# A recommender head on one core: the gathers of table rows are paced by TensorE's progress

### What is the reference?

```python
users, items = interactions[:, 0], interactions[:, 1]      # 2048 pairs
x = concat([users_emb_w[users], items_emb_w[items]])        # 2048 x 64
h = relu(x @ w1.T + b1)                                     # 2048 x 128
h = relu(h @ w2.T + b2)                                     # 2048 x 128
cross = one_hot(items, 1250)
y = sigmoid(concat([cross, h]) @ w_head.T + b_head)         # 2048 x 1250
```

### What was edited?

From tile 4 on, POOL issues the item gather of tile t only once PE has transposed tile t-4, and the user gather of tile t only once layer 1 of tile t-4 is done. The wait for the rows of t-4 stays.

```diff
+AHEAD = 4
...
                 if t >= IN_FLIGHT:
                     pool.wait_ge(s_rows[t - IN_FLIGHT], 32)
+                if t >= AHEAD:
+                    pool.wait_ge(s_xT, t - AHEAD + 1)
                 at = t * ROW
                 nc.gpsimd.indirect_dma_start(
                     out=rows[:, at + UD:at + ROW], out_offset=None, in_=item_rows,
                     in_offset=bass.IndirectOffsetOnAxis(ap=idx[:, 2 * t + 1:2 * t + 2], axis=0),
                 ).then_inc(s_rows[t], 16)
+                if t >= AHEAD:
+                    pool.wait_ge(s_l1, t - AHEAD + 1)
                 nc.gpsimd.indirect_dma_start(
                     out=rows[:, at:at + UD], out_offset=None, in_=user_rows,
                     in_offset=bass.IndirectOffsetOnAxis(ap=idx[:, 2 * t:2 * t + 1], axis=0),
                 ).then_inc(s_rows[t], 16)
```

### What did one profiled run look like?

The page is one execution under the profiler, slowest core; times in us unless marked ns, Lnnn a source line. Parts: engine busy times, 40 slices in busy tenths (PEclk is TensorE's granted clock), DMA queues, the critical chain, the costliest instruction groups (busy, mean ns, idle before and its releaser), DMA issues.

```text
span 94.9 us, 915 instructions
## 1 busy us (share of the span) xinstructions
PE 61.6 (65%) x284; PEld 48.0 (51%) x284; DVE 42.7 (45%) x111; ACT 40.4 (43%) x91; POOL 31.3 (33%) x38
## 2 busy tenths in 40 slices
PE   3998942900650003900049999999999999999910
PEld 2442622700530003600048888888888888878800
DVE  5427330200400300000071667887878887879730
ACT  0546121220000003000052587787787787789850
POOL 2677787777777777770000000000000000000000
PEclk9999999588555555596555699999999999999999
DMA  0799898989989999898104144755664624676893
GB/s 9 218 342 314 251 279 251 262 219 371 301 240 282 275 282 279 314 257 295 60 8 176 59 190 156 272 216 201 270 248 187 240 81 192 274 314 249 324 348 114
DMA packets 8368, 21.86 MB, mean 230 GB/s; under 512 B 1580, under 2 KB 2476, under 8 KB 8364
## 3 DMA queue, kind: packets, MB, share of 16 engines
q0 software_dynamic: 2816, 10.77, 37.2%
q1 hardware_dynamic: 4972, 10.29, 28.4%
q10 hardware_dynamic: 576, 0.76, 2.6%
HBM read 11.56 MB, written 10.24 MB: 230 GB/s over the span
## 4 chain that ended last, share of the span: by engine, by line
PE 46%; another core or an unknown queue 35%; ACT 6%; DMA 4%; DVE 3%; issue 2%; ACTq 1%; DVEq 0%
PE acc L358 32%; DMA w_hid_f<-w_hiddenT 4%; PE ps_h L354 3%; ACT rows L308 2%; PE ps_x L338 2%; PE ps_h L350 2%; PE ps_h L349 2%; DVE w_hid_lo L211 1%; PE acc L386 1%; ACT h2T_hi L298 1%; PE acc L391 1%; PE acc L389 1%; PE acc L388 1%; PE acc L354 1%
## 5 line engine op out<-in xcount | busy, mean ns | idle before, releaser
L242 DVE TENSOR_TENSOR rows<-acc,rows 128x625 f32<-128x625 f32 (+2 forms) x35 | 25.9, 749 | 13.4 <-remote 9.3
L308 ACT ACTIVATE rows<-rows 128x625 f32<-128x625 f32 (+2 forms) x35 | 23.3, 677 | 0.9 <-DVE rows L242 0.8
L179 POOL DMA_INDIRECT rows<-item_rows,idx x16 | 15.3, 959 | 6.0 <-issue 4.6
L225 DVE CAST embT<-ps_x 128x128 fp32r<-128x128 f32 x16 | 4.7, 292 | 27.7 <-remote 21.7
L183 POOL DMA_INDIRECT rows<-user_rows,idx x16 | 15.2, 951 | 4.9 <-issue 4.9
L294 ACT ACTIVATE h1T<-ps_h,b_sb 128x128 f32<-128x128 f32 x16 | 5.9, 368 | 25.5 <-remote 20.0
L349 PE MATMUL ps_h<-embT,w1T_hi 128*128 128x128 f32 x16 | 4.3, 270 | 15.4 <-ACT h2T_f L303 8.5
L354 PE MATMUL ps_h<-h1T,w2T_sb 128*128 128x128 f32 x30 | 6.8, 312 | 11.5 <-ACT h1T L294 11.5
L298 ACT ACTIVATE h2T_hi<-ps_h,b_sb 128x128 fp32r<-128x128 f32 x15 | 5.5, 367 | 19.3 <-remote 12.8
L349 PEld LDWEIGHTS ps_h<-embT,w1T_hi 128*128 128x128 f32 x16 | 3.2, 200 | 17.1 <-DVE embT L225 15.0
L358 PE MATMUL acc<-w_hid_hi,h2T_lo 128*128 128x512 f32 (+1 forms) x39 | 11.7, 413 | 0.0
(11 more groups left out here) (39 smaller groups left out, 58.6 us busy)
## 6 DMA issues: line engine op xcount, KB each, us to landing
probs<-rows SPq DMA_DIRECT2D x20, 312.5 KB
probs<-rows SPq DMA_DIRECT2D x3, 625.0 KB
probs<-rows SPq DMA_DIRECT2D x6, 256.0 KB
w_hid_f<-w_hiddenT ACTq DMA_DIRECT2D x1, 625.0 KB
rows<-item_rows,idx POOLq DMA_INDIRECT x16
rows<-user_rows,idx POOLq DMA_INDIRECT x16
probs<-rows SPq DMA_DIRECT2D x2, 113.0 KB
probs<-rows ACTq DMA_DIRECT2D x1, 113.0 KB
```

What stands on the lines that cost most here:

```text
L179: nc.gpsimd.indirect_dma_start(out=rows[:, at + UD:at + ROW], out_offset=None, in_=item_rows, in_offset=bass.IndirectOffsetOnAxis(ap=idx[: ...
L225: nc.vector.tensor_copy(embT[:], ps_x[:, 0:P]).then_inc(s_embT, 1)
L242: nc.vector.tensor_tensor(logits(t, c, n), acc[t % SLOTS][:, c:c + n], logits(t, c, n), ALU.add).then_inc(s_sum, 1)
L308: nc.scalar.activation(logits(t, c, n), logits(t, c, n), ACT.Sigmoid).then_inc(s_prob, 1)
```

### How fast was the old version?

| What | Value |
|---|---|
| device time, median of 3 | 96.23 us (95.9 to 97.02) |
| time of the profiled execution | 96.66 us |
| its span in the profile | 94.9 us |
| PE busy | 61.6 us (65%) |
| DVE busy | 42.7 us (45%) |
| ACT busy | 40.4 us (43%) |
| POOL busy | 31.3 us (33%) |
| moved by DMA | 21.86 MB, mean 230 GB/s |
| queue of the gathers (q0) | 10.77 MB, 37.2% of the span of 16 engines |
| queue q1 | 10.29 MB, 28.4% of the span of 16 engines |

### Faster or slower?

The kernel now needs 24.6% less time.

The changed kernel takes 72.92 us (median of 10 runs, 71.5 to 73.81), the kernel before 96.37 us beside it (median of 10). The ratio is 0.7545, with a 95% interval of 0.7433 to 0.7657: about a quarter less time. The ratio is taken from the fast runs of both kernels, so it is not quite that of the two medians. The profiled execution of the changed kernel took 72.36 us, and its span is 70.2 us against 94.9.

A forecast was written before the change was run, and what follows sets the result against it. It took compute engines to be held up through saturated DMA engines, with transfers bounding the changed kernel: 72 to 81 us from about 3 us on, so 75 to 84, middle 80, plus 4 for hold-ups: 84 us, range 76 to 95.

The forecast's parts named there:

- Most of the 30 us from 18 to 48: The stretch where gathers run and PE, DVE and ACT hardly work; most of its 30 us was to go.
- the transfers as the new floor: Whole kernel after the change: 21.86 MB at 269 to 305 GB/s takes 72 to 81 us, ending at 75 to 84.
- The cause that it named: From 18 to 48 us: compute engines held up by something travelling through the saturated DMA engines, probably their own instructions.
- the 4 us for hold-ups that stay: While gathers and stores fill the DMA engines together, some hold-ups stay; 4 us added to the middle, 80.
- The way to the other side: Hold-ups of 5.7 us for each second of 13 tiles, clock at 0.50: about 103 us; slower by over 1% 0.12.

### Why was the prediction right and wrong?

**The main cause.** The kernel before issued its 32 gathers one every 1.25 us without a break, and while it did, the increments of TensorE's semaphores (the counters that tell the other engines that a matmul is done) arrived up to 12 us late, so ScalarE and VectorE stood with their operands ready until 48 us. The waits put breaks into the run: the first comes after 12 gathers, and the hold-ups of microseconds end at 20 us. That how closely the gathers follow one another does it, with no tie to TensorE, is shown by a kernel with no wait on TensorE, in which GpSimd only does a 0.43 us memset ahead of each gather: one gather every 1.55 us, no late increment, 71.9 us against 95.91 for the kernel before (ratio 0.748), as much as the change itself gives (0.7545). The equal times are in part chance: that kernel has no late increments, but its VectorE waits 13.7 us in all for rows that come later.

**Direction, right; size, too small.** The prediction was 84 us, 76 to 95; measured 72.92. It forecast 12 us less, and 23.5 came off. It said that gathers and head run one after the other before the change and overlap after it, that at about 19 us GpSimd stops, and that within some 3 us the engines go on. GpSimd's last gather before its stop ended at 17.82 us and VectorE resumed at 19.88. It had GpSimd wait for layer 1 of tile 2; what stopped it was the item gather's wait for the transpose of tile 2. Most of the 30 us from 18 to 48 were to go; 24.3 went.

**The step that failed: the transfers as the new floor.** The prediction divided 21.86 MB by the 269 to 305 GB/s of the saturated stretches, which gave 72 to 81 us and, from 3 us on, an end at 75 to 84. Those stretches hold almost nothing but gathers, and a DMA share of 0.93 with gathers alone is not the rate of gathers and stores together: that was 405 GB/s from 36 to 60 us. At 405 GB/s the 21.86 MB would need 54 us and end at about 57, well before the 70.2 us of the span. What sets the time in its place is TensorE: the chain that ends last is its work for 79% of the span, and from 24 to 65 us it is nearly always busy. The Trainium skill, page "DMA: Bandwidth & Descriptors", section "Where 436 GB/s comes from", puts the ceiling of the ports at 435 GB/s; the 405 to 412 GB/s of this kernel's fullest windows lie just under it. The same section says that between HBM and SBUF a limit of about 358 GB/s per core binds; the windows here, with one core running, lie above that, and the measurement decides.

**The cause that it named failed too, and with it the 4 us for hold-ups that stay.** The prediction held that something that travels through the saturated DMA engines, probably the engines' own instructions, held them up. No run bears that out. With half the bytes of the gathers the DMA engines were half idle and the hold-up stayed (96.92 us; it ended at 47.84 us, where it had ended at 47.95). It read the end of the hold-up as about when the gathers had drained, but their last packet ended at 46.10 us with all bytes and at 44.28 with half. Nor were the DMA engines saturated to the end: from 40.3 to 47.9 us of the kernel before their share was 0.59, while TensorE, VectorE and ScalarE did nothing. With plain loads from SyncE in place of the gathers the DMA engines were full at 1.04 and TensorE was busy 30.00 of 30.00 us. The before trace records only four packets of instructions in the span, the first at 57.6 us, after all the hold-ups. Hold-ups did stay once gathers and stores overlapped, but small: increments 0.2 to 1.0 us late between 32 and 51 us. From the copy of tile 3's transpose to the end it is 46.5 us, against 44.7 with the plain loads, which puts what the small ones cost at some 2 us, as an estimate, and not 4. The Trainium skill, page "SBUF — State Buffer", section "Who interferes with whom", says that DMA never contends with a compute engine; the plain loads agree. The same section says "PE and ACT never wait on anyone", of SBUF's ports; the measurement decides that a kernel can't build on this for semaphores, since here TensorE's increments came 12 us late beside GpSimd's gathers.

**The way to the other side** was a hold-up with every batch that overlaps a store, with the clock at 0.50, 103 us. Its terms don't give that figure by themselves: half of 13 tiles at 5.7 us are 37 us, and the base that they are added to isn't named. It didn't come: after 24 us the granted clock was 1.00 (2.4 GHz) up to 60 us, where the stretch from 24 to 31 us before had 0.50 (1.2 GHz) after TensorE had stood idle for 5.4 us.

**What the two waits do.** The item wait alone gave 73.33 us. The number of tiles ahead matters: 8 instead of 4 took 82.17 us, 9.25 us more; 21 gathers instead of 12 went out unbroken, and the hold-up of microseconds ended at 32.5 us instead of 19.9. Waiting for landings two tiles back instead, with no wait on TensorE, gave 76.41 us.

**What stays open.** What path TensorE's increments share with GpSimd's gathers is not seen in any trace. A plain load issued by GpSimd wasn't tried, so it may be the indices or the engine that issues. That the matmuls' results were ready when the increments were not is argued from TensorE going on with the next matmuls, since the profile models the ends of matmuls. A gather every 1.45 us still left increments 1.5 to 3.1 us late, and where between 1.45 and 1.55 the last lateness goes is not known.

### What carries over to other kernels?

When several engines stand with their operands ready and the releaser is unnamed, compare the end of the producer's instruction with the start of its consumer: a gap of microseconds, where 0.04 us is usual, is a late semaphore and not a late operand. Run gathers from GpSimd no further ahead than their landing time needs, and pace them; here a wait on progress, a wait on earlier landings and a plain pause gave back 21% to 25% of the time. For a floor set by transfers, take the rate from a stretch with the same mix of reads and writes, not from the gathers alone.

### What did the runs show of the hardware that was not expected?

- TensorE's semaphore increments arrive late while gathers go out every 1.25 us: up to 12.0 us late in the kernel before, and 0.01 to 0.02 us once the gathers had ended. ScalarE's and VectorE's increments came within 0.03 us in the same traces.
- The last increment that an unbroken run held back came at 1.40 to 1.43 us per gather, counted from the start of the first: 12 gathers, 2.91 to 19.86 us, and with the item wait alone 2.91 to 20.06; 21 gathers, 2.92 to 32.50; 32 gathers, 2.91 to 47.96, with half the bytes 2.90 to 47.85, and at one gather every 1.33 us 3.08 to 48.98. With a gather every 1.25 us the last one was 2.0, 3.4 and 5.0 us past by then.
- The late increments keep step. In the kernel before they arrived at 24.11, 31.10, 36.70 and 47.93 us, which is 15, 20, 24 and 32 times 1.41 us from the start of the first gather, to within 0.1 us. With a gather every 1.45 us they came about 1.45 or 2.9 us apart. It looks as if each gather left one opening for them; no trace shows what that opening is.
- The pace of the gathers sets the time steeply: one every 1.25 us 96 us, 1.33 us 96.4, 1.45 us 84.9, 1.55 us 71.9, all with no wait on TensorE. At 1.55 us VectorE's waits for rows, 13.7 us, are part of the time.
- The clock follows: the 29.5 us of the hold-up with half the bytes ran at a granted 0.50 (1.2 GHz) with TensorE busy 6.15 us of them. From 24 to 60 us of the changed kernel, with TensorE busy 35.19 of 36.00 us, it was 1.00 (2.4 GHz).
- Gathers and stores together moved 405 GB/s, gathers nearly alone 269 to 305.
